# Where a recurrent step transposes its hidden state, ahead of the input products or behind them

## What was changed

The helper `turn_pe` is gone, and its waits and transposes stand in `step_pe` itself. Before, the first half of `hb` was transposed ahead of all products of the step, and the second half between the input products of R and those of ZA and ZB. Now the four groups of input products (XN, R, ZA, ZB) come first; then each half is transposed right ahead of the four blocks of R that read its copy in `hT`. ScalarE, VectorE, GpSimd and the transfers are as before.

```diff
-    def turn_pe(self, e, i, half):
-        b, turned = ((self.BANK_TA, self.ha_turned), (self.BANK_TB, self.hb_turned))[half]
-        self.h_ready.wait_ge(e, 2 * i + half + 1)
-        if half == 0:
-            self.sq_ready.wait_ge(e, 2 * (i - 1))
-        self.hT_ready.wait_ge(e, 2 * i - 1)
-        for c in range(2):
-            t = e.transpose(self.bank[b][:, c * P:(c + 1) * P], self.hb[:, half * self.Q + c * P:half * self.Q + (c + 1) * P], self.prog.ident[:, :])
-        t.then_inc(turned.up(), 1)
-
     def step_pe(self, e, i):
         every, cA, cB = slice(0, self.HALF), slice(0, self.Q), slice(self.Q, self.HALF)
-        R, HN, XN, ZA, ZB = range(5)
-        self.turn_pe(e, i, 0)
+        R, HN, XN, ZA, ZB, TA, TB = range(7)
+        ident, Q = self.prog.ident, self.Q
         self.t_ready.wait_ge(e, i)
         self.product(e, XN, 2, None, every, True, True, i).then_inc(self.xn_mm.up(), 1)
         self.r_ready.wait_ge(e, i)
         self.product(e, R, 0, None, every, True, False, i)
         self.z_ready.wait_ge(e, 2 * i)
-        self.turn_pe(e, i, 1)
         self.product(e, ZA, 1, None, cA, True, False, i)
         self.product(e, ZB, 1, None, cB, True, False, i)
-        for half, order in enumerate(((0, 4, 1, 5), (2, 6, 3, 7))):
+        for half, (b, order, turned) in enumerate(((TA, (0, 4, 1, 5), self.ha_turned), (TB, (2, 6, 3, 7), self.hb_turned))):
+            self.h_ready.wait_ge(e, 2 * i + half + 1)
+            if half == 0:
+                self.sq_ready.wait_ge(e, 2 * (i - 1))
+            self.hT_ready.wait_ge(e, 2 * i - 1)
+            for c in range(2):
+                t = e.transpose(self.bank[b][:, c * P:(c + 1) * P], self.hb[:, half * Q + c * P:half * Q + (c + 1) * P], ident[:, :])
+            t.then_inc(turned.up(), 1)
             self.hT_ready.wait_ge(e, 2 * i + half + 1)
             for kc in order:
                 mm = self.product(e, R, 0, kc, every, False, kc == 7, i)
```

## What the kernel has to compute

```python
h0 = hidden_states.mean(axis=1) @ ctx_w.T + ctx_b
xw = hidden_states @ gru_w_ih.T
def step(h, xw_t):
    hw = h @ gru_w_hh.T
    xr, xz, xn = jnp.split(xw_t, 3, axis=-1)
    hr, hz, hnn = jnp.split(hw, 3, axis=-1)
    r = jax.nn.sigmoid(xr + hr)
    z = jax.nn.sigmoid(xz + hz)
    n = jnp.tanh(xn + r * hnn)
    h_new = (1.0 - z) * n + z * h
    return (h_new, h_new)
_, hs = jax.lax.scan(step, h0, jnp.swapaxes(xw, 0, 1))
...
x = x + _L3_ffn_ref(_layernorm(x, axis=-1), ...)
```

## Where the time went without the edit

| | |
|---|---|
| median of 3 runs | 3669.82 us (3662.82 to 3671.34) |
| the profiled execution, its own time | 3669.82 us |
| span of its trace | 3668.1 us |
| TensorE matmuls (PE) | 3079.0 us, 84% of the span |
| VectorE (DVE) | 2009.6 us, 55% |
| ScalarE (ACT) | 1338.1 us, 36% |
| granted TensorE clock, mean of the span | 0.913 of full speed |
| first transposes of `hb` in step 0, last ones of the loop's end | 2589.4 us, 3408.3 us after the span's start |

### One profiled run, no edit

How to read it: one execution, slowest core, us unless ns; L and a number is a source line. 1 busy time by engine, 2 the same in 40 slices (tenths; PEclk the granted TensorE clock), 3 DMA queues, 4 the chain that set the end, 5 groups by cost and what they waited for, 6 DMA issues and landing times. The chain is left out here.

```text
span 3668.1 us, 64901 instructions
## 1 busy us (share of the span) xinstructions
PE 3079.0 (84%) x23914; PEld 1979.5 (54%) x23914; DVE 2009.6 (55%) x6137; ACT 1338.1 (36%) x3783; POOL 694.3 (19%) x1501
## 2 busy tenths in 40 slices
PE   6999997777679986887677885655899999999799
PEld 5888874555347764555445663324344444444465
DVE  4888875555226656659865556564333333232544
ACT  1444432333228772235366774542111111111222
POOL 1433330000017760023104562110000000000000
PEclk8999998999789997987788997777899999999899
DMA  3000000000011110120021110005000000000100
GB/s 91 26 24 24 26 18 6 1 1 1 4 28 43 41 40 7 39 61 1 16 40 51 36 33 16 1 1 178 1 1 1 1 1 1 1 1 1 39 1 12
DMA packets 164818, 83.62 MB, mean 23 GB/s; under 512 B 78803, under 2 KB 158678, under 8 KB 164310
## 3 DMA queue, kind: packets, MB, share of 16 engines
q1 hardware_dynamic: 164502, 79.47, 8.4%
HBM read 75.75 MB, written 3.67 MB: 22 GB/s over the span
## 5 line engine op out<-in xcount | busy, mean ns | idle before, releaser
L3074 PE MATMUL bank<-WhhT,hT 128*64 128x512 f32 (+1 forms) x4096 | 672.7, 486 | 0.0
L3074 PEld LDWEIGHTS bank<-WhhT,hT 128*64 128x64 f32 x4096 | 291.5, 137 | 352.3 <-issue 274.7
L1188 POOL TENSOR_SCALAR probs<-probs,rinv 128x257 f32<-128x257 f32 x512 | 236.8, 482 | 169.6 <-DVE rinv L1099 169.6
L1005 ACT ACTIVATE probs<-probs,nbias 128x257 f32<-128x257 f32 x512 | 254.7, 507 | 0.0
L3255 POOL COPY rb<-hT 128x512 f32<-128x512 f32 x32 | 35.7, 1117 | 885.3 <-ACT hT L3141 860.3
L925 PE MATMUL bank<-ident,probs 128*128 128x128 f32 x1024 | 140.8, 281 | 63.0 <-POOLq L1189 62.9
L3230 DVE TENSOR_TENSOR pr<-hb,bank 128x512 f32<-128x512 f32 x32 | 22.0, 687 | 310.1 <-PE bank L3120 310.1
L729 POOL TENSOR_SCALAR probs<-probs,rinv 128x257 f32<-128x257 f32 x256 | 120.1, 482 | 278.0 <-DVE rinv L667 278.0
L925 PEld LDWEIGHTS bank<-ident,probs 128*128 128x128 f32 x1024 | 110.3, 141 | 93.4 <-POOLq L1189 84.7
L551 ACT ACTIVATE probs<-bank,nbias 128x257 f32<-128x257 f32 x256 | 119.3, 472 | 81.6 <-DVE rinv L667 70.8
L477 PE MATMUL bank<-kvT,qh 128*128 128x257 f32 x512 | 136.9, 391 | 4.5 <-ACT kvT L542 4.5
(11 more groups left out here) (658 smaller groups left out, 6800.8 us busy)
## 6 DMA issues: line engine op xcount, KB each, us to landing
kvT<-in_ctx_T SPq DMA_DIRECT2D x128, 128.5 KB
raw<-in_L_ffn_gru_w_hh SPq DMA_DIRECT2D x24, 512.0 KB, 4.4
kv<-in_ctx SPq DMA_DIRECT2D x64, 128.0 KB
kv<-in_ctx SPq DMA_DIRECT2D x32, 256.0 KB
W<-in_L_ffn_W SPq DMA_DIRECT2D x64, 64.0 KB, 2.1
v_last<-v_last SPq DMA_DIRECT2D x192, 8.0 KB, 1.6
mask_u<-in_mask_BxSxS_bk SPq DMA_DIRECT2D x64, 32.1 KB, 1.9
mask_u<-in_mask_Bx1xSxS_bf SPq DMA_DIRECT2D x64, 32.1 KB, 1.9
```

Source lines behind the costliest of these rows:

```text
L1005: i = e.activation(s, s, ACT.Exp, bias=self.nbias[v][:, r:r + 1], scale=self.scale, accum_out=self.rows_sum[v][:, r:r + 1])
L1188: e.tensor_scalar(s, s, self.rinv[v][:, r:r + 1], 1.0, ALU.mult, ALU.mult)
L3074: mm = e.matmul(self.bank[b][hf * BATCH:(hf + 1) * BATCH, 0:n], lhs, rhs, start=start, stop=stop, tile_position=(0, hf * BATCH))
```

## A guess before measuring

The prediction took TensorE to bound the 32 recurrent steps of the last stage. Two halves of 0.68 us made 1.36 us a step and 43.5 us over 32 steps, added to the old kernel's time: 3713 us, range 3699 to 3727.

## On the chip

Run time went up by 1.1%.

| | before | after |
|---|---|---|
| median of 6 runs | 3673.06 us (3662.82 to 3678.84) | 3710.6 us (3708.06 to 3719.94) |
| span of the profiled execution | 3668.1 us | 3702.4 us |
| TensorE matmuls busy | 3079.0 us | 3084.8 us |
| granted TensorE clock, mean of the span | 0.913 | 0.913 |

The new kernel is slower: the ratio is 1.0107, with a 95% interval of 1.0088 to 1.0126, which is 32 to 46 us. The difference of the medians is 37.5 us, that of the spans 34.3 us.

The account below looks back on a forecast made before the run.

Parts of the forecast that it names:

- TensorE as the pacemaker: In the last stage's 32 recurrent steps, TensorE matmuls are busy 106.00 of 106 us, so TensorE's losses are the kernel's.
- The order as the cause: In each of 32 steps, products reading a half still to be copied follow each transpose pair, so in-order TensorE stands still.
- The size: Per half, 0.61 us exposed plus 0.07 estimated: 0.68 us; 1.36 us a step, 43.5 us over 32 steps.
- The 0.12 us: Delay from another engine's end to the waiting TensorE load; added to 0.84 us, it makes 0.97 us.
- The 0.07 us for a bare load: Estimated extra per half for a weight load that no matmul hides any more, some 0.07 us.
- The other side: Matmuls in flight cover the copy, or waits fall into slack: about 3672 us; chance of within 0.3% 0.05.
- The clock: In the recurrent steps it is at its full level, 1.00, so short pauses have nothing to win back.

## Afterwards

### Why the prediction was right, and which of its terms were too large

**The main cause.** The kernel became 37.5 us slower (3673.06 to 3710.6 us) because two short copies of ScalarE in each of the 32 steps, which ran under input products before, now hold TensorE up. The new trace has 64 waits of TensorE for the copy of `hT`; the old one had none. From one weight load to the next across a pair of transposes it was 0.36 us and is 0.89, so 0.53 us are bare, 1.06 us a step and 33.9 us over 32 steps, against 34.3 us between the two traced executions. Doubling the copy in the new order took the kernel to 3739.58 us, and in the old order it cost nothing (ratio 0.9985, 0.9971 to 0.9999). Two blocks of products put over the second copy took away half of the loss (3691.75 us, against 3676.26 for the kernel before, measured beside it).

**TensorE as the pacemaker.** The prediction said that what TensorE loses in a step is lost by the kernel, as its matmuls were busy for 106.00 of 106 us in these steps. That held: the step grew by just the two pauses, and VectorE and ScalarE did the same work within a longer step (2009.6 and 2010.6 us of VectorE over the whole span, 1338.1 and 1339.0 of ScalarE).

**The order as the cause.** It said that each pair of transposes would be followed by products that read a half not yet copied, and that TensorE, working in order, would stand still. Both held. The Trainium skill says the same of the order in "PSUM — Partial Sum Buffer", section "Engine vs sequencer instructions": a weight load can overlap matmuls in flight, but matmuls start and complete in program order. The trace agrees: TensorE's matmuls stand idle for 0.46 us ahead of the products behind the wait, and none of the later ones starts ahead of them; the weight load too waited, and started 0.70 us behind the end of the one before it.

**The size.** It put 0.68 us on each half: 0.84 us to the end of the copy, 0.12 us from there to the next load, less 0.36, and 0.07 for a load that nothing hides. The first and the 0.36 were right. The 0.12 us had been read from a single load, which waited for VectorE at the start of the first step, at a granted clock of 0.50. Behind ScalarE's copy the load starts after 0.05 us (3140.61 to 3140.66), and behind VectorE too 0.05 is the usual figure: the transposes' load behind the last write of `hb` in the trace of the kernel before comes 0.05 us after it (3433.76 to 3433.81), at a clock of 1.00. Why the one took 0.12 is not shown. The 0.07 us for a bare load stood on no row, and they don't show: the products behind the transposes start 0.01 us behind their load in both orders, so the load was as bare before. So 0.53 us was the right term, and 33.9 us rather than 43.5 the sum.

That the forecast of 3713 us lay only 2.4 us from the measured 3710.6 is luck. The sum was 9.6 us too large, and two differences that the prediction didn't reason about filled most of the gap: the kernel before measured 3673.06 us over six runs and not the 3669.82 that it started from, and the medians are 37.5 us apart where the steps account for 33.9. That last difference lies within the spread of the runs (3708.06 to 3719.94 us for the new kernel, whose traced execution took 3704.09). The interval of the ratio, 32 to 46 us, holds both 33.9 and 43.5; the traces alone tell them apart.

**The other side.** The way to no change was that matmuls still in flight, or slack hidden in the records, would cover the copies. Neither did: the step grew by the two pauses to the hundredth of a microsecond (1.06 us). The clock played no part: it was granted in full, 1.00 (2.4 GHz), in these steps before and after, in spite of 3.69 us of idle time in 106.

**The place of the transposes.** That they stand behind the input products costs nothing by itself. With both pairs together right behind all input products the time was 3676.2 us against 3676.26, ratio 0.9999 (0.9989 to 1.0008), and the step took 26.36 us, as before the change: its one wait of 0.17 us more and one break of the products less, at some 0.15 us, all but cancel, and nothing is left for the place.

### What to carry to other kernels

When an engine that is never idle hands work to another and needs it back, look at what stands between the hand-over and the first reader: here 0.84 us from the transposes' load to the end of the copy, of which 0.36 pass before the next load could come anyway, so about half a microsecond of independent products belongs between. Moving independent work up to clear the way for dependent work can be the costly direction. If such filler is scarce, put the two hand-overs together, so that the second covers the first, and the work on the first half covers the second; here that took the whole loss back. The 0.17 us a step that the longer wait still costs come back nearly whole, because TensorE's products are broken off once a step less, at some 0.15 us each time.

### What the runs showed of the hardware that was not expected

- Breaking off a run of products for a pair of transposes costs TensorE some 0.15 us beside the transposes themselves, even where nothing is waited for. Four blocks of products between two pairs of transposes took 3.59 us from load to load, where unbroken ones take 3.43; in the kernel before, four pairs of loads took 1.87 us instead of 1.72. With both pairs of transposes together the step took 26.36 us, as in the kernel before, though the waits alone would have made it 0.17 us longer: it has one such break less. At a break the kernel goes from products on half of the array's columns (128x64 weights) to transposes over all of them (128x128) and back. The Trainium skill has a rule that bears on it: "TensorEngine Tiling (Array Packing)", section "Key Properties", says that a change of the tiling mode drains the engine. The trace agrees in so far as the transposes' load comes 0.96 us behind the last pair of product loads, where the next pair would come after 0.43. That the change of mode is what costs, and not something else about the transposes, no run took by itself.
- A weight load that waits for another engine starts 0.05 us after that engine's end, behind ScalarE's copy as behind VectorE's write of `hb` (3433.76 to 3433.81 in the kernel before, where 0.05 is also the middle of 160 such waits for VectorE at a granted clock of 1.00). The 0.12 us at the start of the first step was not the usual figure, and a price that is paid 64 times shouldn't be taken from one row.
